# One attention stage with its norm and operands inside the quads, and a mixture fused with its norms, in an eight-layer network

## The edit

The norm ahead of an attention, the operands and the quads are one stage. Two batches are prepared ahead of the first quad. The batch two ahead is prepared inside the quads: its tokens are normalised tile by tile on ScalarE and turned on TensorE in the second quad of a batch, its queries, keys and values are projected at the ends of the second, third and last quad, and GpSimd splits the parts. Everything that ScalarE takes out of PSUM passes through one ring of three banks in a fixed order, max tiles and the rotary attention's last matmuls through a ring of two double banks. The quads are unrolled, without a hardware loop. The rotary attention's stage also takes in the norm behind the layer before it, and the mixture takes in the norms on both of its sides, batch by batch.

```diff
+class Ring:
+    def __init__(self, banks, names):
+        self.banks = banks
+        self.number = {name: n for n, name in enumerate(names)}
+    def bank(self, name):
+        return self.banks[self.number[name] % len(self.banks)]
+    def count(self, name):
+        return self.number[name] + 1
+    def room(self, name):
+        return max(0, self.number[name] + 1 - len(self.banks))
...
+AHEAD = 2
...
+def attention_layer(c, tag, w, scale, tables=None, reload=None):
...
+    def items(b):
+        swap = lambda kind: ((kind, b), (kind + "_swap", b)) if rope else ((kind, b),)
+        return {"n": (("n", b),), "q": swap("q"), "k": swap("k"), "v": (("v", b),)}
+    def beside(i, k):
+        kind = {(1, 2): "n", (1, 3): "q", (2, 3): "k", (3, 3): "v"}.get((i % TPB, k))
+        b = i // TPB + AHEAD
+        return items(b)[kind] if kind and b < B else ()
+    def for_scalar():
+        for b in range(AHEAD):
+            for kind in ("n", "q", "k", "v"):
+                yield from items(b)[kind]
+        yield "turn", 0
+        for i in range(QUADS):
+            for k in range(4):
+                for g in range(4):
+                    yield "score", i, k, g
+                if k == 1 and i < LAST:
+                    yield "turn", i + 1
+                yield from beside(i, k)
+    def for_vector():
+        for i in range(2):
+            for m in range(8):
+                yield "max", i, m
+        for i in range(QUADS):
+            for k in range(4):
+                if rope and k == 1 and i >= 1:
+                    yield "pick", i - 1
+                if i + 2 < QUADS:
+                    yield "max", i + 2, 2 * k
+                    yield "max", i + 2, 2 * k + 1
+        yield "pick", LAST
+    acts = Ring([c.bank(4), c.bank(5), c.bank(7)], for_scalar())
+    maxes = Ring([c.bank(0, 2), c.bank(2, 2)], for_vector())
...
+    def split_parts(eng, ch, b, n):
+        a, f = part[:, slot_of(b, n), :, :], full[:, n, :]
+        if rope:
+            ch.mark(eng.tensor_tensor(f, f, cos_t, ALU.mult))
+            ch.next(eng.tensor_tensor(other[:, n, :], other[:, n, :], sin_t, ALU.mult))
+            ch.next(eng.tensor_tensor(f, f, other[:, n, :], ALU.add))
+        ch.next(eng.tensor_copy(a[:, 0, :], f))
+        ch.next(eng.tensor_tensor(f, f, a[:, 0, :], ALU.subtract))
+        ch.next(eng.tensor_copy(a[:, 1, :], f))
+        eng.tensor_tensor(a[:, 2, :], f, a[:, 1, :], ALU.subtract).then_inc(part_done[n], 1)
...
+            store(0, 0)
+            store(0, 1)
+            sp.wait_ge(q_pads, 1)
+            sp.wait_ge(k_pads, 2)
+            sp.wait_ge(k_ones, 1)
+            load(0)
+            load(1)
+            store(1, 0)
+            store(1, 1)
+            load(2)
+            load(3)
+            max_rows(0)
+            if by_tokens:
+                load(4)
...
+            def operand(b, n):
+                pool.wait_ge(act_taken, acts.count(items(b)["qk"[n]][-1]))
+                if b >= AHEAD:
+                    pool.wait_ge(stored[slot_of(b, n)], 16 * (b // AHEAD))
+                split_parts(nc.gpsimd, ch, b, n)
...
+            for b in range(AHEAD):
+                turn_tokens(b)
+                queries(b)
+                keys(b)
+                project_values(b)
+            for i in range(2):
+                operands_set(i)
+                for m in range(8):
+                    if (i, m) == (1, 4):
+                        turn_max(0)
+                    max_tile(i, m)
+            for i in range(QUADS):
+                b = i // TPB + AHEAD
+                for k in range(4):
+                    if k == 0:
+                        pe.wait_ge(max_in[i % RING], 16 * (i // RING + 1))
+                    score_tile(i, k, 0)
+                    score_tile(i, k, 1)
+                    if k >= 1:
+                        pv(i, k - 1)
+                    elif i >= 1:
+                        pv(i - 1, 3)
+                    score_tile(i, k, 2)
+                    score_tile(i, k, 3)
+                    if rope and k == 1 and i >= 1:
+                        pick(i - 1)
+                    if i + 2 < QUADS:
+                        if k == 0:
+                            operands_set(i + 2)
+                        max_tile(i + 2, 2 * k)
+                        max_tile(i + 2, 2 * k + 1)
+                    if k == 1 and i < LAST:
+                        turn_max(i + 1)
+                    if b < B and (i % TPB, k) == (1, 2):
+                        turn_tokens(b)
+                    if b < B and (i % TPB, k) == (1, 3):
+                        queries(b)
+                    if b < B and (i % TPB, k) == (2, 3):
+                        keys(b)
+                    if b < B and (i % TPB, k) == (3, 3):
+                        project_values(b)
+            pv(LAST, 3)
+            if rope:
+                pick(LAST)
...
+            for i in range(QUADS):
+                b = i // TPB + AHEAD
+                for k in range(4):
+                    exps(i, k)
+                    if k == 1 and i < LAST:
+                        rows(i + 1)
+                    at = 4 * (i % TPB) + k
+                    if b < B and 1 <= at <= 4:
+                        of_x.apply_tile(act, c.n, c.x, TPB * b + at - 1)
+                    if rope and b + 1 < B and 5 <= at <= 8:
+                        of_o.apply_tile(act, c.o, c.o, TPB * b + at - 1)
+                    if b < B and at == 6:
+                        copy_tokens(b)
+                    if b < B and at == 7:
+                        keep(b, 0)
+                    if b < B and at == 11:
+                        keep(b, 1)
+                    if b < B and at == 15:
+                        keep_values(b)
...
+            if rope:
+                o_spread(0)
+                o_spread(1)
+                add(0)
+            x_spread(0)
+            order_weights()
+            nc.vector.memset(q_words[64:96, :, :].rearrange("p s t -> p (s t)").bitcast(I32), 0).then_inc(q_pads, 1)
+            if rope:
+                o_spread(2)
+                add(1)
+            x_spread(1)
+            nc.vector.memset(k9[MAX_ROW:128, :, :], 1.0).then_inc(k_ones, 1)
+            if rope:
+                add(2)
+            x_spread(2)
+            operand(0, 0)
+            operand(1, 0)
+            for i in range(2):
+                for m in range(8):
+                    take(i, m)
+            for i in range(QUADS):
+                r, b = i % TPB, i // TPB + AHEAD + 1
+                for k in range(4):
+                    if k == 0 and i >= 1:
+                        out(i - 1)
+                    if k == 1 and i >= 1:
+                        normalise(i - 1)
+                    if i + 2 < QUADS:
+                        take(i + 2, 2 * k)
+                        take(i + 2, 2 * k + 1)
+                    if rope and b < B and (r, k) == (0, 2):
+                        o_spread(b)
+                    if rope and b < B and (r, k) == (2, 2):
+                        add(b)
+                    if b < B and (r, k) == (3, 2):
+                        x_spread(b)
...
+    def spread(self, dve, src, b):
+        for t in range(TPB * b, TPB * b + TPB):
+            self.nc.vector.bn_stats(self.stats[:, t, :], src[:, t, :]).then_inc(self.stats_done, 1)
+        dve.wait_ge(self.stats_done, TPB * (b + 1))
+        for t in range(TPB * b, TPB * b + TPB):
+            self.nc.vector.bn_aggr(self.mv[:, t, :], self.stats[:, t, :]).then_inc(self.mv_done, 1)
+    def factors(self, pool, b):
+        at = slice(TPB * b, TPB * b + TPB)
+        pool.wait_ge(self.mv_done, TPB * (b + 1))
+        self.nc.gpsimd.tensor_scalar(self.var_eps[:, at], self.mv[:, at, 1], LN_EPS, None, ALU.add).then_inc(self.shift_done, 1)
+        self.nc.gpsimd.tensor_scalar(self.shift[:, at], self.mv[:, at, 0], -1.0, None, ALU.mult).then_inc(self.shift_done, 1)
+        pool.wait_ge(self.shift_done, 2 * b + 2)
+        self.nc.gpsimd.tensor_tensor(self.scale[:, at], self.var_eps[:, at], self.minus_half[:, 0:TPB], ALU.pow).then_inc(self.scale_done, 1)
+        pool.wait_ge(self.scale_done, b + 1)
+        self.nc.gpsimd.tensor_tensor(self.shift[:, at], self.shift[:, at], self.scale[:, at], ALU.mult).then_inc(self.factors_done, 1)
+    def apply_tile(self, act, dst, src, t):
+        act.wait_ge(self.factors_done, t // TPB + 1)
+        self.nc.scalar.activation(dst[:, t, :], src[:, t, :], ACT.Identity, bias=self.shift[:, t:t + 1],
+                                  scale=self.scale[:, t:t + 1]).then_inc(self.normed, 1)
...
+def elastic_mixture(c, d, small, out):
...
+            for g in range(STEPS):
+                b, e = divmod(g, MIX)
+                if g + 1 < STEPS:
+                    up(g + 1)
+                if b + 1 < B and e == 2:
+                    turn(b + 1)
+                if b + 1 < B and e == 3:
+                    gate(b + 1)
+                down(g)
...
+            of_o.spread(dve, c.o, 0)
+            first_norm(0)
```

(155 more changed lines are left out.)

870 lines of the change are left out of this document (379 added, 491 removed).

## The program it belongs to

```python
x = x + ln(L0_attn(ln(x)))     # touched: norm before, projections, softmax attention
x = x + ln(L0_ffn(ln(x)));  x = x + ln(L1_attn(ln(x)));  x = x + ln(L1_ffn(ln(x)))
x = x + ln(L2_attn(ln(x)));  x = x + ln(L2_ffn(ln(x)))
x = x + ln(L3_attn(ln(x)))     # touched: the norms before, projections, rotation, attention
x = x + ln(L3_ffn(ln(x)))      # touched: the norms before and behind, the mixture

def L0_attn(x):                # 16 heads of width 8, heads cut from tokens by a plain reshape
    Q, K, V = (x @ Wq.T).reshape(H, b, s, 8), (x @ Wk.T).reshape(H, b, s, 8), (x @ Wv.T).reshape(H, b, s, 8)
    y = softmax(Q @ K^T) @ V + x
    return (y - mean(y, over s and d)) / sqrt(var(y) + eps)

def L3_attn(x):                # 16 heads of width 8 cut from channels
    q, k, v = split(x @ Wqkv.T + bqkv)
    q, k = rope(q), rope(k)
    return softmax(q @ k^T / sqrt(8)) @ v  @ Wout.T + bout

def L3_ffn(x):                 # four experts, 128 -> 512 -> 128
    u = sigmoid(x @ Wu.T + bu)
    y[e] = relu(x @ W1[e] + b1[e]) @ W2[e] + b2[e]
    return sum over i of where(ceil(4u) >= i, u / i, 0) * y[(token + i - 1) % 4]
```

## The kernel as it stood

| what | us |
|---|---|
| median of 3 runs | 2471.12 |
| the three runs | 2436.83, 2471.12, 2471.49 |
| the profiled execution, its own time | 2424.76 |
| the profiled execution, span of the trace | 2423.0 |
| busy: PE, DVE, ACT, POOL | 1679.4, 1376.5, 1121.6, 651.0 |
| first norm: first statistics on DVE begin | 21.74 |
| first attention: first max tile | 129.2 |
| rotary attention: statistics of the norm begin in the stretch | 1520 to 1540 |
| rotary attention: first max tile | 1654.8 |

### Its profile

One profiled execution on the slowest core, in us unless ns is written; L12 is line 12 of the kernel. 1 busy time (PEld: TensorE's weight loads), 2 busy tenths in 40 slices (PEclk: granted clock), 3 DMA queues, 4 the chain that ended last, 5 costly groups with the idle time before them and its releaser, 6 DMA issues. The chain is left out here.

```text
span 2423.0 us, 30093 instructions
## 1 busy us (share of the span) xinstructions
PE 1679.4 (69%) x8625; PEld 859.8 (35%) x8625; DVE 1376.5 (57%) x3051; ACT 1121.6 (46%) x2093; POOL 651.0 (27%) x1168
## 2 busy tenths in 40 slices
PE   3389999992469952605530185346999999759995
PEld 2212222221346642503430164121333333347774
DVE  4578888865822462034468711646778787453334
ACT  4237777774431241216640031423777777553343
POOL 3222222215510035161051875542000000040002
PEclk9779999995756965756755588576999999959997
DMA  3311111100000003100004022121111111010001
GB/s 80 117 34 50 50 48 48 47 17 0 1 1 1 1 1 101 33 20 1 0 5 135 4 43 26 42 98 42 48 46 44 49 44 46 2 35 0 0 0 35
DMA packets 84907, 84.54 MB, mean 35 GB/s; under 512 B 35927, under 2 KB 67522, under 8 KB 84694
## 3 DMA queue, kind: packets, MB, share of 16 engines
q1 hardware_dynamic: 74902, 76.43, 9.5%
q0 software_dynamic: 7680, 6.06, 1.5%
q10 hardware_dynamic: 2240, 1.05, 0.2%
HBM read 59.78 MB, written 25.17 MB: 35 GB/s over the span
## 5 line engine op out<-in xcount | busy, mean ns | idle before, releaser
L881 DVE TENSOR_REDUCE arena<-psum 128x2 f32<-128x1024 f32 x512 | 603.2, 1219 | 148.6 <-PE psum L731 145.6
L850 ACT ACTIVATE arena<-psum 128x512 f32<-128x512 f32 x1024 | 581.7, 596 | 202.3 <-PE psum L750 180.5
L750 PE MATMUL psum<-arena 99*128 99x512 bf16 x1024 | 390.4, 389 | 20.0 <-ACT arena L850 8.6
L731 PE MATMUL psum<-arena 72*128 72x512 bf16 x1024 | 322.1, 397 | 30.7 <-PEq L448 13.1
L344 ACT ACTIVATE arena<-arena 128x128 f32<-128x128 f32 x512 | 208.4, 481 | 219.9 <-POOL arena L260 194.5
L760 PE MATMUL psum<-arena 128*32 128x512 f32 x2048 | 275.4, 610 | 1.9 <-ACT arena L850 1.9
L332 PE MATMUL psum<-arena 128*128 128x128 f32 x256 | 71.2, 433 | 271.5 <-ACT arena L344 271.5
L750 PEld LDWEIGHTS psum<-arena 99*128 99x128 bf16 x1024 | 98.2, 99 | 403.2 <-ACT arena L850 338.1
L257 POOL TENSOR_SCALAR arena<-arena 128x4 f32<-128x4 f32 x104 | 26.3, 253 | 650.3 <-DVE arena L186 642.7
L691 POOL TENSOR_TENSOR arena<-arena 128x16 bf16<-128x16 f32 x64 | 13.9, 217 | 671.6 <-DVE arena L881 420.1
L183 DVE BATCH_NORM_STATS2 arena<-arena 128x6 f32<-128x128 f32 x512 | 110.3, 278 | 86.9 <-DMA arena<-sw_rows_out,arena 33.7
(11 more groups left out here) (374 smaller groups left out, 2493.8 us busy)
## 6 DMA issues: line engine op xcount, KB each, us to landing
arena<-L_q_parts SPq DMA_DIRECT2D x192, 96.0 KB
arena<-L_k_parts SPq DMA_DIRECT2D x192, 96.0 KB
L_q_parts<-arena SPq DMA_DIRECT2D x16, 384.0 KB, 3.2
L_k_parts<-arena SPq DMA_DIRECT2D x16, 384.0 KB, 3.2
arena<-in_L_ffn_w SPq DMA_DIRECT2D x1, 2048.0 KB, 10.5
ec_result<-arena SPq DMA_DIRECT2D x1, 2048.0 KB, 9.8
arena<-in_L_ffn_fc2s SPq DMA_DIRECT2D x1, 2048.0 KB, 16.3
ec_normed<-arena SPq DMA_DIRECT2D x1, 2048.0 KB, 8.7
```

The costliest lines, as they stand in the source:

```text
L731: last = nc.tensor.matmul(max_bank[m % 2][:, 512 * h:512 * h + 512], a.columns(q9[0:QK_ROWS, s, :], m // 2, 128 * (2 * (m % 2) + h), 128), ...
L750: nc.tensor.matmul(score_bank[g % 2], a.columns(k9[0:ROWS, s, :], g, 128 * k, 128), a.columns(q9[0:ROWS, s, :], g, 0, 512), start=True, st ...
L850: nc.scalar.activation(prob[:, k % 2, g, :], score_bank[g % 2], ACT.Exp, scale=a.scale).then_inc(probs, 1)
L881: nc.vector.tensor_reduce(neg_max[:, s % 2, col:col + 2], max_bank[m % 2].rearrange("p (h t) -> p h t", h=2), axis=AX.X, op=ALU.max, negat ...
```

## Measured

New time over old: 0.9353, so faster.

The changed kernel takes 2296.65 us (median of 4 runs, 2291.10 to 2303.05); the kernel before takes 2457.46 us in the runs beside it. The ratio is 0.9353 with a 95% interval of 0.9264 to 0.9442: faster by 6.5%, 161 us.

What follows compares the result with a forecast made beforehand. The prediction took TensorE to set the pace in the quads and to idle ahead of them, waiting for all eight batches. Savings of 65 + 80 + 50 - 54 + 10, about 150 of 2471, gave 2310 us, between 2240 and 2380.

Steps and rivals of the forecast that it cites:

- The prologues: Norm start to first max tile: about 107 us falls to 42 in the first attention, 135 to 55 in the rotary.
- The preparation moved into full quads: Six batches' preparation joins quads where TensorE is full: 3.6 us a batch, 5.3 with rotation, costing 54 us in all.
- The third ScalarE bank: A third PSUM bank for what ScalarE copies out in the attention quads may return 10 us.
- The mixture with its norms: In the mixture, weights' wait and norms go under other work: 60 us, less 10 for transposes and gates, saves 50.
- The strongest way to the other side: In 64 quads, fixed ring order starves exponentials: 3 us each, 192 in all, time about 2460 us; no separate chance given.
- The sum: Whole kernel: 65 + 80 + 50 - 54 + 10, about 150 us saved of 2471, put at 2310 us.

## Afterwards

### Why the prediction was right on the total, in part by luck, and wrong on one term

The main cause of the measured gain is that an attention no longer waits for all eight batches before its first max tile. From the norm's first statistics to that tile the first attention went from 107.5 to 37.3 us, the rotary one from 135.7 to 46.1: 160 us in all. With the first attention alone put back to its old stages, 70.0 us came back ahead of its first max tile and the quads kept their pace. The rotary attention was not put back alone; for it the two traces speak. Part of the old prologue was a block behind the first loads, but with those loads spread in the old kernel only 9.8 and 19.1 us went.

*The prologues, from the norm's statistics to the first max tile, forecast at 42 and 55 us, a gain of 145.* Right in mechanism, and a little too careful in size: 37.3 and 46.1. In the first attention norm, projections and operands take 19.5 us up to the first store, for 22 forecast, and store and first loads 17.8, for 20.

*The preparation moved into full quads, forecast to cost 54 us.* Right in mechanism: with it left out, the quads fell from 418.0 to 398.1 and from 465.6 to 435.0 us, 50.5 together. It is not free for running beside exponentials; its matmuls keep TensorE busy 22.2 us in the first attention's quads and 32.5 in the rotary one's. That the size came out so near is in part luck. The forecast took a projection as 813 ns, which is the mean of one of its two records, in the old prologues at granted clocks of 0.79 and 0.66. In the quads a projection kept TensorE busy 1.03 us (12.3 us for 12). For a batch's transposes and values the forecast leaves 2.0 us beside two projections; they took 1.65 (9.9 us for six batches).

*The third ScalarE bank, forecast to return some 10 us.* This is the step that failed, in its size. Without preparation the quads took 411.4 and 447.6 us with two banks and 398.1 and 435.0 with three, so in the forecast's own sum, where preparation is priced with three, the bank is worth 25.9 us. Cut from the changed kernel, it is worth more: with two banks and all preparation the quads took 446.4 and 493.3 us for 418.0 and 465.6, 56 us more. The forecast gave no row for its 10 us, and it took TensorE, busy 345 of 350 us, for full. ScalarE's idle time ahead of the exponentials shows the bank: of 330 us in the first attention's quads it waited 62.6 on score matmuls with two banks and preparation, 43.5 with three, and without preparation 75.4 and 67.7. With two, a projection that waits to be copied out holds half of the ring. TensorE's score matmuls waited 12.4 us on such copies in these 330 us, and with three banks not at all. So the same preparation costs 81 us in place of 50, 35.0 for 19.9 in the first attention. Without the bank the change would have given 77 us back in the quads (446.4 and 493.3 against the old 419.9 and 442.5) where it gave 21.

The Trainium skill, Perfetto Trace Analysis, says under "Identifying the Most-Contended Engine" that matmul busy time is a poor measure of how near TensorE is to its limit and points to the weight loads' busy time and the share of peak instead. The traces agree: weight loads were busy 98 of 350 us in the old first quads and 96 of 300 in the new ones, so TensorE did more per us, the preparation included, while its matmul row read full both times. The Trainium skill, Perfetto Trace Analysis, says under "Matmuls" that matmul groups should rotate through PSUM banks, so that emptying one overlaps the next. Two banks rotate as well as three; that the third was worth 28 us in an attention with preparation fits this.

*The mixture with its norms, forecast at 50 us.* Near: 46.2 in the traces, and 46.6 with the old mixture alone put back. The stretch ahead of the experts' first matmul gave 39.3 us and the one behind their last 17.5, less 10.2 by which the experts' own stretch grew, near the 10 forecast for the work that joins it. The wait for the weights went under other work as forecast, but TensorE does not gain it: it waits 10.6 us for the first batch's norm where it waited 9.2 for the weights.

*The strongest way to the other side, TensorE starved by the fixed order at 3 us a quad.* It did not come: against the old kernel, the 32 quads with all preparation took 1.9 us less in the first attention and 23.1 more in the rotary one, 0.7 us a quad there.

*The sum, 150 us and 2310 in all.* The terms give 151 and so 2320; the forecast wrote 2310, 10 us less without a reason. The touched stretches gave 185 us and the medians 161, 2296.65 us. Of the 35 us that the sum left out, 15 lie in the prologues and 16 in the bank. That the whole time came nearer than that is luck, at least in part: layers that the change does not touch, which the forecast took as fixed, ran 54 us longer in the changed kernel's profiled execution than in the old one's. How much of that stands in the medians was not separated. The old kernel with only its first loads spread had them as long, 1025.1 us, so this need not be a price of the change.

### What to carry to other kernels

When a stage first makes all its operands and then uses them, read the time to the first use: what lies there beyond one or two batches' preparation can go, while the work that moves comes back at its own price on the full engine, here 50 of 160 us. Before adding such work to a full pipeline, count the PSUM banks that the extra results hold on the way to ScalarE; one more bank doubled its worth here once preparation shared the ring. And where an untouched stage varies by more than the term in question, compare stretches between marked instructions, not whole times.

### What the runs showed of the hardware that was not expected

The test-time learner, one of the layers that the change does not touch, is the same code in every kernel. It takes 164 to 227 us from the first matmul of one of its lines (of 48) to the last start of another (of 32). Its two lines in the kernel before, in the changed kernel, and in the changed kernel with two banks in ScalarE's ring:

```profile
L1132 PE MATMUL psum<-arena x48: 592/697/1220, 689.4 to 859.4; 128*128 128x512 f32 x48
...
L1111 PE MATMUL psum<-arena x32: 592/617/1062, 703.2 to 875.4; 128*32 128x512 f32 x32
```

```profile
L1194 PE MATMUL psum<-arena x48: 592/1061/1222, 616.8 to 820.8; 128*128 128x512 f32 x48
...
L1173 PE MATMUL psum<-arena x32: 592/1061/1063, 630.6 to 843.9; 128*32 128x512 f32 x32
```

```profile
L1194 PE MATMUL psum<-arena x48: 592/697/1220, 645.5 to 792.9; 128*128 128x512 f32 x48
...
L1173 PE MATMUL psum<-arena x32: 592/617/1062, 659.3 to 812.2; 128*32 128x512 f32 x32
```

That is 186.0, 227.1 and 166.7 us. The matmuls take 592 ns at the one clock and near 1061 at the other; the medians of the 48 tell at which most of them ran, 697 or 1061. A stretch of the changed kernel's learner, then of the two-bank kernel's:

```profile
690.00:730.00 40.00, 37.77 (x131) 24.89 (x130) 13.35 (x36) 7.22 (x13) 0.00 (x0) 0.57 0.00 1
```

```profile
720.00:760.00 40.00, 36.40 (x216) 24.75 (x214) 16.39 (x49) 11.91 (x23) 0.00 (x0) 1.00 0.00 1
```

TensorE is busy 36 to 38 of 40 us in both, but the granted clock is 0.57 in one and 1.00 in the other, that is mostly 1.2 GHz and 2.4 GHz. Ahead of these stretches both learners began at 0.50, with TensorE busy 31.8 of 39 us and 33.1 of 40. The Trainium skill, TensorE: Matmul & The Clock Gate, says under "What's actually happening" that the clock is gated to half unless recent activity releases it; the two durations agree, but these rows do not show why one execution was released and another was not, and no run here tried that. The fusion alone does not decide it: of fused kernels, the one with two banks had 166.7 us and the changed one 227.1; of old ones, the kernel before had 186.0 and the one with its first loads spread 227.2. The changed kernel with no batch prepared inside the quads took 2180.85 to 2185.26 us in three executions and 2229.24 and 2240.14 in two, of which only the 2229.24 was traced (215.9 us in the learner). Of the 54 us by which the untouched layers differ, 41 are the learner's. The layer ahead of the rotary attention (expert choice) took 98.2 us from its first to its last matmul in the kernel before, 117.5 in the changed one, and 116.1 to 118.0 in the other six traces, those of the old kernel with spread loads included. The remaining layers took a few us less and were not followed.
